# Distance stage of a fused perceiver kernel: statistics, row norms and the way back of the distances

### What does this kernel compute?

```python
x: (32, 64, 256), ctx_1024: (32, 256, 256)
def _layernorm(x, eps=1e-05):
    return (x - mean(x)) / sqrt(var(x) + eps)
def _pairwise_euclidean(a, b):
    aa = sum(a * a, -1)[:, None]; bb = sum(b * b, -1)[None, :]
    return sqrt(maximum(aa + bb - 2.0 * a @ b.T, 0.0))
def _align_one(small, large):
    D = _pairwise_euclidean(small, large)
    R = _dtw_cost(D)          # R[i,j] = D[i,j] + min(up, left, diagonal)
    path = _backtrack(R)
    return zeros.at[j_idx].add(small[i_idx])
x = x + vmap(_align_one)(ctx_1024, _layernorm(x))
x = x + mamba2(_layernorm(x), ...)
x = x + experts(_layernorm(x), ...)
```

### What does the change do?

Four things. (1) The statistics are taken for a quarter of x (four tiles) at a time: the first quarter ahead of the loop, each other one inside it, after tile 0, 4 and 8 of the loop; the reciprocal follows one tile later. x is loaded accordingly: quarter 0, two context tiles, quarter 1, two context tiles, and quarters 2 and 3 inside the loop. (2) The norm of a row of normed x is computed as 256 times the variance times the squared reciprocal, on DVE, four columns at a time; the ACT square of every tile, with its semaphore, is gone. (3) The distances are fetched back by quarters of the batches (eight batches, all 64 rows): those of quarters 0, 1 and 2 are issued in the loop after the stores of tiles 5, 9 and 13, the last one after the loop, and the recurrence waits for all four before its first step. (4) The loops are unrolled, which also makes all addresses constants. PE waits for the sums of squares of the context just ahead of their matmuls.

```diff
-            def ahead(engine, fetch, finish):
-                def tiles(it, last=False):
-                    for k in range(CR):
-                        ...
-                with engine.Fori(1, a_it - 1) as it:
-                    tiles(it)
+            QT = NT // 4
+            def ahead(fetch, finish, between):
+                fetch(0)
+                for n in range(NT):
+                    if n + 1 < NT:
+                        fetch(n + 1)
+                    finish(n)
+                    between(n)
@@ SyncE
-                    def load(n, k, before):
-                        wait(sp, ctx_in[k], before * 16)
-                        wait(sp, a_c_t, (n - CR + 1) * 2)
-                        wait(sp, a_mm, n - CR + 1)
+                    def load(n):
+                        k = n % CR
+                        if n >= CR:
+                            sp.wait_ge(a_mm, n - CR + 1)
+                        sp.dma_start(cr[:, k], ctx_tiles[:, n * PAIR:n * PAIR + PAIR]).then_inc(ctx_in[k], 16)
-                    for q in range(4):
-                        tokens(q)
-                        if q == 0:
-                            load(0, 0, 0)
-                    ...
-                    for par in range(2):
-                        sp.wait_ge(dist_out[par], 16 * NT // 2)
-                    sp.wait_ge(s_const, 1)
-                    quarter = T // 4
-                    for q in range(4):
-                        for g in range(BLOCKS):
-                            sp.dma_start(Dk[32 * g:32 * g + 32, CHUNK * g + quarter * q:CHUNK * g + quarter * q + quarter, :],
-                                         dist[:, quarter * q:quarter * q + quarter, BI * g:BI * g + BI]
-                                         ).then_inc(dist_in[q], 16)
+                    def fetch_distances(q):
+                        for par in range(2):
+                            sp.wait_ge(dist_out[par], 16 * QT // 2 * (q + 1))
+                        if q == 0:
+                            sp.wait_ge(s_const, 1)
+                        b = slice(NB // 4 * q, NB // 4 * q + NB // 4)
+                        for g in range(BLOCKS):
+                            sp.dma_start(Dk[32 * g + b.start:32 * g + b.stop, CHUNK * g:CHUNK * g + T, :],
+                                         dist[b, :, BI * g:BI * g + BI]).then_inc(dist_in[q], 16)
+                    tokens(0)
+                    load(0)
+                    load(1)
+                    tokens(1)
+                    load(2)
+                    load(3)
+                    for n in range(NT):
+                        if n + CR < NT:
+                            load(n + CR)
+                        if n in (1, 5):
+                            tokens(n // 4 + 2)
+                        store(n)
+                        if n % 4 == 1 and n > 4:
+                            fetch_distances(n // 4 - 1)
+                    fetch_distances(3)
@@ DVE
+                    def tile_stats(q):
+                        t = range(QT * q, QT * q + QT)
+                        v.wait_ge(s_x[q], 16)
+                        for i in t:
+                            ins = v.bn_stats(bn_a[:, i, :], X[:, i, :])
+                        ch.link(ins)
+                        for i in t:
+                            ins = v.bn_aggr(mv_a[:, i, :], bn_a[:, i, :])
+                        ins.then_inc(a_norm, 1)
+                    def tile_scales(q):
+                        t = slice(QT * q, QT * q + QT)
+                        v.wait_ge(a_sd, q + 1)
+                        ch.link(v.reciprocal(rs_a[:, t], sd_a[:, t]))
+                        ch.link(v.tensor_tensor(bb[:, t], rs_a[:, t], rs_a[:, t], ALU.mult))
+                        ch.link(v.scalar_tensor_tensor(bb[:, t], mv_a[:, t, 1], float(D), bb[:, t], ALU.mult, ALU.mult))
+                    def between(n):
+                        q = n // 4 + 1
+                        if q < 4 and n % 4 == 0:
+                            tile_stats(q)
+                        if q < 4 and n % 4 == 1:
+                            tile_scales(q)
+                    tile_stats(0)
+                    tile_scales(0)
+                    normalise(0)
+                    ahead(fetch, clamp, between)
+                    for q in range(4):
+                        v.wait_ge(dist_in[q], 16 * BLOCKS)
@@ DVE, recurrence
-                        if c * CHUNK % (T // 4) == 0 and c * CHUNK < T:
-                            v.wait_ge(dist_in[c * CHUNK // (T // 4)], 16 * BLOCKS)
@@ ACT
-                        act.activation(sq[:, :], xn[:, par, :], ACT.Square, accum_out=bb[:, bass.ds(n, 1)]).then_inc(a_sq, 1)
+                    def spread(q):
+                        t = slice(QT * q, QT * q + QT)
+                        act.wait_ge(a_norm, q + 1)
+                        act.activation(sd_a[:, t], mv_a[:, t, 1], ACT.Sqrt, bias=eps1[:, :]).then_inc(a_sd, 1)
+                    def between(n):
+                        if n % 4 == 0 and n // 4 + 1 < 4:
+                            spread(n // 4 + 1)
@@ PE
-                        pe.wait_ge(a_aa, n + 1)
-                        pe.wait_ge(a_aa_act, n + 1)
                         for b in range(PAIR):
                             ...
+                            pe.wait_ge((a_aa, a_aa_act)[b], n + 1)
```

More of the change, by code:

```diff
@@ L155, in perceiver @@
         a_mm = sem("a_mm")
-        a_sq = sem("a_sq")
         a_clamp = sem("a_clamp")
@@ L215, in perceiver @@
             xn = tb("a_xn", [P, 2, D])
-            sq = tb("a_sqj", [P, D])
             sqd = tb("a_sqd", [P, 2 * PAIR, D])
@@ L279, in total @@
                 return sum(count(k) for k in range(i % ring, i + 1, ring))
-            a_it = NT // CR
-            def ahead(engine, fetch, finish):
-                def tiles(it, last=False):
-                    for k in range(CR):
[L287 to L293, removed]
-                with engine.Fori(1, a_it - 1) as it:
-                    tiles(it)
-                tiles(a_it - 1, last=True)
-            def stores_before(n, par):
-                return (n - par) * 8
+            QT = NT // 4
[6 more added lines that the diff above has]
+                    between(n)
             with nc.Block() as block:
@@ L360, in tokens @@
                         sp.dma_start(X[:, t, :], x_rows[:, t, :]).then_inc(s_x[q], 16)
-                    def load(n, k, before):
-                        wait(sp, ctx_in[k], before * 16)
-                        wait(sp, a_c_t, (n - CR + 1) * 2)
-                        wait(sp, a_mm, n - CR + 1)
-                        sp.dma_start(cr[:, k], ctx_tiles[:, bass.ds(n * PAIR, PAIR)]).then_inc(ctx_in[k], 16)
+                    def load(n):
[3 more added lines that the diff above has]
+                        sp.dma_start(cr[:, k], ctx_tiles[:, n * PAIR:n * PAIR + PAIR]).then_inc(ctx_in[k], 16)
                     def weights():
@@ L391, in weights @@
                         return n
-                    def store(n, par):
-                        wait(sp, a_root, n + 1)
-                        sp.dma_start(dist_rows[bass.ds(n * P, P), :], ds[:, par, :]).then_inc(dist_out[par], 16)
-                    for q in range(4):
-                        tokens(q)
-                        if q == 0:
-                            load(0, 0, 0)
[L403 to L408, removed]
@@ L409, in _, with store @@
-                    for k in range(CR):
-                        store((a_it - 1) * CR + k, k % 2)
-                    for par in range(2):
-                        sp.wait_ge(dist_out[par], 16 * NT // 2)
-                    sp.wait_ge(s_const, 1)
-                    quarter = T // 4
-                    for q in range(4):
-                        for g in range(BLOCKS):
-                            sp.dma_start(Dk[32 * g:32 * g + 32, CHUNK * g + quarter * q:CHUNK * g + quarter * q + quarter, :],
-                                         dist[:, quarter * q:quarter * q + quarter, BI * g:BI * g + BI]
-                                         ).then_inc(dist_in[q], 16)
+                    def store(n):
+                        sp.wait_ge(a_root, n + 1)
+                        sp.dma_start(dist_rows[n * P:n * P + P, :], ds[:, n % 2, :]).then_inc(dist_out[n % 2], 16)
@@ L441, in _ @@
                     ch = Chain(v, dve_done)
[L442 to L460, removed]
@@ L462, in fetch @@
-                    def fetch(n, k, inside):
-                        par = k % 2
+                    def tile_stats(q):
[7 more added lines that the diff above has]
+                        ins.then_inc(a_norm, 1)
@@ new lines, in tile_scales, with normalise @@
+                    def tile_scales(q):
[4 more added lines that the diff above has]
+                        ch.link(v.scalar_tensor_tensor(bb[:, t], mv_a[:, t, 1], float(D), bb[:, t], ALU.mult, ALU.mult))
+                    def normalise(n):
+                        if n >= 2:
+                            v.wait_ge(a_x_t, n - 1)
```

(57 more changed lines are left out.)

### Where does the old version spend its time?

One profiled execution on the slowest core, in us unless ns is written; L12 is line 12 of the kernel. 1 busy time (PEld: TensorE's weight loads), 2 busy tenths in 40 slices (PEclk: granted clock), 3 DMA queues, 4 the chain that ended last, 5 costly groups with the idle time before them and its releaser, 6 DMA issues.

```text
span 942.4 us, 16933 instructions
## 1 busy us (share of the span) xinstructions
PE 802.1 (85%) x5686; PEld 614.0 (65%) x5686; DVE 704.1 (75%) x1692; ACT 363.5 (39%) x660; POOL 440.9 (47%) x371
## 2 busy tenths in 40 slices
PE   4996656406989999988999898899998988999897
PEld 3772212104768887776888677688876776888676
DVE  5564999996588887679888575998875589888534
ACT  3663213200345442354454324354441444444323
POOL 4000000000159995135899612579981245999413
PEclk9998858856989999798999889899998898999979
DMA  5549837503401111032111101410110001111001
GB/s 190 185 150 208 231 94 210 170 1 136 177 35 46 35 46 46 24 109 82 46 46 43 52 1 45 145 56 36 46 69 2 34 34 68 46 44 59 1 23 67
DMA packets 79461, 73.94 MB, mean 78 GB/s; under 512 B 23177, under 2 KB 62098, under 8 KB 79250
## 3 DMA queue, kind: packets, MB, share of 16 engines
q1 hardware_dynamic: 62018, 57.21, 19.3%
q10 hardware_dynamic: 17360, 15.63, 5.3%
HBM read 58.48 MB, written 13.11 MB: 76 GB/s over the span
## 4 chain that ended last, share of the span: by engine, by line
PE 55%; issue 9%; DVE 6%; POOL 2%; ACT 1%; DMA 1%; DVEq 0%; POOLq 0%; ACTq 0%
PE bank L960 13%; PE bank L908 8%; PE bank L909 8%; PE bank L910 7%; PE bank L1014 4%; PE bank L986 3%; PE bank L999 3%; DVE d_acc L1385 2%; PE bank L933 2%; PE bank L206 2%; PE bank L1092 2%; PE bank L1097 1%; POOL d_hh_low L1273 1%; PE bank L1094 1%; PE bank L1093 1%
## 5 line engine op out<-in xcount | busy, mean ns | idle before, releaser
L1385 DVE SCALAR_TENSOR_TENSOR d_acc<-bank,cw,d_acc 128x504 f32<-128x504 f32 (+2 forms) x192 | 140.9, 734 | 56.6 <-ACT d_acc L1154 51.9
L1226 POOL TENSOR_TENSOR d_steps<-d_da_s,tri 128x1024 fp32r<-128x1024 f32 x64 | 127.3, 1992 | 31.0 <-DVE d_da_s L1357 31.0
L1273 POOL TENSOR_TENSOR d_hh_low<-d_th,d_hh_up 128x256 fp32r<-128x256 f32 x72 | 51.8, 742 | 180.7 <-ACT d_th L1209 180.7
L960 PE MATMUL bank<-w_out,d_yg 128*128 128x256 f32 x512 | 132.0, 403 | 2.3 <-POOL d_yg L1246 2.3
L908 PE MATMUL bank<-d_XT,w_in 128*128 128x512 f32 x264 | 118.5, 449 | 8.2 <-DVE d_acc L1385 8.2
L1237 POOL TENSOR_TENSOR d_M<-d_decay,d_G 128x512 f32<-128x512 f32 x64 | 96.9, 1513 | 33.1 <-DVE d_G L1430 14.7
L960 PEld LDWEIGHTS bank<-w_out,d_yg 128*128 128x128 f32 x512 | 95.8, 197 | 20.5 <-POOL d_yg L1246 3.5
L909 PE MATMUL bank<-d_XT_low,w_in 128*128 128x512 f32 x264 | 107.6, 407 | 0.0
L910 PE MATMUL bank<-d_XT,d_w_tile 128*128 128x512 f32 x256 | 103.8, 405 | 0.0
L1219 POOL MEMSET d_gate<- 128x4 f32 x1 | 0.1, 111 | 212.4 <-POOLq L302 212.4
L1246 POOL TENSOR_TENSOR d_yg<-d_y,d_zs 128x512 f32<-128x512 f32 x64 | 82.5, 1288 | 34.3 <-DVE d_y L1420 33.9
(11 more groups left out here) (216 smaller groups left out, 1765.6 us busy)
## 6 DMA issues: line engine op xcount, KB each, us to landing
cr<-in_ctx_dram SPq DMA_DIRECT2D x32, 512.0 KB, 5.3
d_w_tile<-w_low SPq DMA_DIRECT2D x64, 256.0 KB, 2.5
d_e_tile<-e_lower SPq DMA_DIRECT2D x36, 256.0 KB, 2.5
cr<-in_L_attn_W_in_dram ACTq DMA_DIRECT2D x16, 256.0 KB, 5.1
w_low<-cr ACTq DMA_DIRECT2D x16, 256.0 KB, 4.6
e_upper<-cr ACTq DMA_DIRECT2D x9, 256.0 KB, 2.1
e_lower<-cr ACTq DMA_DIRECT2D x9, 256.0 KB, 2.7
w_e<-e_upper SPq DMA_DIRECT2D x1, 2304.0 KB, 13.1
```

Of the source, the lines that this page charges most:

```text
L960: mm = pe.matmul((p_o0, p_o1)[t // 2][:, D * (t % 2):D * (t % 2) + D], lhsT=yg[:, c % 2, P * t:P * t + P], rhs=w_out[:, c, :], start=(c == ...
L1226: pool.tensor_tensor(steps[:, c % 2], da_s[:, :, 2 * c:2 * c + 2].rearrange("p q (h o) -> p q h o", o=1).broadcast_to([P, 2 * GT, 2, T]), ...
L1273: pool.tensor_tensor(hh_low[:, n % 2, q], hh[:, n % 2, q], hh_up[:, n % 2, q].bitcast(F32), ALU.subtract).then_inc(sm["h_low"], 1)
L1385: ins = v.scalar_tensor_tensor(a, p_x[:, :].rearrange(AL, t=T)[:, :, 0:T - back], cw[:, c, k:k + 1], a, ALU.mult, ALU.add)
```

### How long did it take before?

| quantity | value |
|---|---|
| median of 3 runs | 945.54 us (945.12 to 946.86) |
| the profiled execution | 944.15 us, span 942.4 us |
| granted TensorE clock, mean | 0.903 |
| PE busy | 802.1 us, 85% |
| DVE busy | 704.1 us, 75% |
| ACT busy | 363.5 us, 39% |
| 0 to 15 us | PE busy 1.94 us, DVE 7.12 us |
| 30 to 70 us (distance loop) | PE busy 40.0, DVE 24.2, ACT 26.6 us, granted clock 1.00 |
| 75 to 80 us | DVE busy 0.00 us, PE 1.98 us |
| 100 to 180 us (recurrence) | DVE busy 76.5 us, PE 47.4 us |

### Did it help?

Slower: a run takes 3.6% more time than it did.

The changed kernel took 982.01 us (median of 6 runs, 978.69 to 984.6) against 946.39 us of the kernel before beside it: a ratio of 1.0365 (95% interval 1.0336 to 1.0395), 35.6 us slower. The profiled execution has a span of 981.0 us at a mean granted clock of 0.902, against 942.4 us at 0.903.

The account below looks back on a forecast made before the run. The prediction took PE to bound the loop to 73.58 us and DVE, over 90% busy, the recurrence from 83.19 us. Terms: -8.0 (earlier start) + 1 (PE stalls) + 1 (late load) = -6 us, giving 939.5 us, range 935.5 to 943.5.

Parts of the forecast that it names:

- The start of the loop: Before the loop: statistics of only the first four tiles come first, so the start comes 8.0 us earlier; this is the gain.
- the forecast 7.4 us: Before the loop: first transposes of x at about 7.4 us, after first-quarter statistics ending at 5.7 us, aggregation, root, reciprocal and norm.
- PE stalls from the statistics in the loop: In the loop: up to 0.5 us of PE stall for each of three quarters of statistics, 1 us in all.
- the square taken from ACT: In the loop: the square that ACT loses ran beside PE, so removing it brings nothing.
- late context loads: In the loop: 2 MB fetched back in three parts share SyncE's queue with the context loads; 1 us added.
- The end: After the loop: last store, then four transfers of 512 KB in all; the 9.13 us wait stays about as is, 0 us.
- The way to the other side: Fetches hold up context ring some 3 us each of three times, last fetch takes 3 us longer: 949 us; slower 0.07.
- what moves the start of the recurrence moves the end: From the recurrence's start at 83.19 us: DVE is over 90% busy, so what moves this start moves the end.

### Why was the prediction wrong?

The prediction was 939.5 us (935.5 to 943.5) with a chance of 0.86 for faster; measured were 982.01 us.

**The main cause.** The fetch by quarters of the batches writes eight neighbouring partitions in each transfer, 64 rows each, instead of 32 partitions and 16 rows. Such transfers moved 48 GB/s, 386 packets of nearly all 256 bytes in 2 us, where the old ones moved 175 GB/s, 1409 packets. With the destination alone spread over 32 partitions (so that the distances stand in the wrong places), everything else of the change as it was, including the moment of issue and the bytes read, the kernel took 942.13 us instead of 982.01. With the eight-partition shape alone put into the kernel before, it took 992.33 us instead of 946.49.

The slow transfers cost twice. In the loop, context loads and stores issued behind them landed late (a load after 11.3 us, 3.4 us before), PE waited 15.0 us in two places and ran at a granted clock of 0.55 and 0.56 for some 6 us after each (5 us lost), and the loop took 78.5 us instead of 58.2. After the loop, the last stores took 12.4 us behind the third quarter (3.0 us before) and the last four transfers 16.2 us (5.6 us for the first four before), so the wait before the recurrence grew from 9.1 to 29.8 us.

**Step by step.**

- The start of the loop was to come 8.0 us earlier: the mechanism was right, the size was 6.3 us (first transposes of x at 9.08 instead of 15.39 us). Of the 1.7 us between the forecast 7.4 us and the measured 9.08, 1.28 are the table load of ACT, which the term left out, and 0.2 the first quarter of x, whose statistics start later (4.48 instead of 4.27 us). In the kernel before ACT waited for the statistics first and for the identity matrix last; its table load was released by the identity and ran at 1.79 us, in the shadow of the loads of x. The change puts the wait for the statistics last, and now the load is released by them, starts at 6.39 us and is on the path. That this order is the reason is read from the two traces and the code; no run changed it alone.
- 1 us was added for PE stalls from the statistics in the loop: none was seen. With the old fetch put back the loop took 58.5 us with the statistics inside, against 58.2 before. That the square taken from ACT brings nothing fits the same two numbers.
- 1 us was added for late context loads: this is the step that failed, together with the next one. It was 20.3 us of longer loop. The term named only bytes, and those too high (three of four quarters are 1.5 MB, not 2), and no rate for them; with transfers over 32 partitions it is 1.5 us. That the shape of a transfer sets its rate was missing there.
- The end, the last store and then a fetch of the same bytes as the first quarter of before, was given 0 us: it was 20.7 us, of which 10.6 are the last four transfers and 9.4 the last stores, which had to land first and stood behind the third quarter. Again the shape was the price: over 32 partitions the wait before the recurrence was 9.19 us. The prediction named the eight partitions and gave them a little either way.
- The way to the other side that it named had the right mechanism, transfers that hold up the context ring and a last fetch that is slow over eight partitions, with 3 us for each of four. The waits were 8.3 and 6.7 us in the loop (behind the first two quarters; the third held up stores instead) and the end grew by 20.7 us, so its 949 us were far too low. The chance of 0.07 for slower was low as well.
- That what moves the start of the recurrence moves the end held: 34.7 us at the start of the recurrence are 38.6 us of span, and 35.6 us between the medians. The reason given, DVE over 90% busy from there on, is right only to about 220 us; over the whole rest of the kernel before (83 to 942 us) DVE was busy 662 of 859 us and PE 737.

**What the rate follows.** The rate was read where nothing but the fetch moves: eight partitions side by side 48 to 49 GB/s, 16 side by side 93, eight at a distance of four 142, 32 side by side 175. For side by side that is about 6 GB/s a partition; for each group of four partitions touched (two, four, eight and eight groups) it is 24, 23, 18 and 22 GB/s. The share of DMA time adds two estimates. How many packets are under way at once goes with the number of partitions: 11.5 and 10.0 for the two shapes of eight, 22.9 and 22.3 for 16 and 32. How long one takes goes with how many are under way for each group of four partitions: 60 ns at 5.8 (eight side by side), 62 at 5.7 (16), 32 at 2.8 (32) and 18 at 1.2 (eight at a distance of four). So what holds the eight neighbours of the changed kernel back is that they are only two such groups, each as fast as in the shapes of 16 and 32; the eight at a distance of four touch eight groups, but with half the packets under way each group moves 18 GB/s instead of 22.

The Trainium skill, SBUF — State Buffer, section "Door 1: The DMA port swizzle", says that the bandwidth of a DMA depends on how many of 16 ports its partitions reach, with each run of four neighbouring partitions on one port, and gives 104 GB/s for partitions 0 to 15 and 189 for 0 to 31, in transfers of 1 MiB; by its asymptote of 27.2 GB/s a port, two ports would give an estimated 54 GB/s. Set against that section, the traces agree in the pattern and within about 11% in size (93, 175 and 49 GB/s, in transfers of 128 or 256 KB). The Trainium skill, DMA: Bandwidth & Descriptors, section "Why a DMA increments its semaphore by 16 and not by 1", says that the slowest dimension longer than one of the two access patterns also decides how many DMA engines take part, which by its rule is eight for eight partitions and 16 for 16 or 32. The traces fit: about half as many packets are under way with eight partitions as with 16 or 32. Which engine moved which packet no trace here shows.

**What stays open.** With the old fetch the changed kernel is faster by 11 us (935.47 against 946.49), but only 6.2 us are there at the start of the recurrence; the other 5 us lie in the 850 us after it, and no run was made to find them. In the two traces, whose stretches after the start of the recurrence differ by 5.6 us, 3.0 us arise where the first group of the Mamba layer begins, between 140 and 156 us past that start: there DVE waited 8.1 us for PE before and 5.1 us with the old fetch put back, and PE was granted 0.62 of the full clock in the kernel before (231.6 to 239 us) and 1.00 in the other (225 to 230 us). Whether the change or chance decides that is not shown.

### What carries over to other kernels?

When a change cuts a transfer along another axis, look at which partitions each piece writes before counting bytes: a fetch "earlier, in smaller parts" that goes from 32 partitions to eight neighbours was 3.6 times slower here, and lost 40 us. The earlier issue won nothing even at the full rate: over 32 partitions the recurrence started at 78.67 us with the fetch in the loop and at 76.95 with all of it behind. A slow transfer is paid also by what is queued behind it and by the other queue, so look for loads and stores that share the DMA engines with it. And when the waits of an engine change their order, look at what ran in their shadow, such as a table load.

### What did the runs show that was not expected?

- The rate of 256-byte pieces into SBUF: 49, 93 and 175 GB/s for 8, 16 and 32 neighbouring partitions, and 142 GB/s for eight partitions at a distance of four. A packet took an estimated 60, 62, 32 and 18 ns in these four.
- A slow fetch also slows the other queue: loads on ACT's queue took 11.1 us to land between 86 and 118 us, beside the third and fourth quarter of the fetch, against 6.5 us between 77.5 and 92 us in the kernel before, beside its own fetch.
- After PE had waited 8.30 us, the granted clock was 0.55 for 6 us and a tile's transposes took 1.97 us instead of 1.09, so a wait of 8.3 us lengthened one tile from 3.6 to 14.5 us (clamps at 43.91 and 58.36 us).
